# The triangles of the transposed graph attention: select by position in place of products with mask tables

**Profiler page.** How to read it: one execution, slowest core, us unless ns; L and a number is a source line. 1 busy time by engine, 2 the same in 40 slices (tenths; PEclk the granted TensorE clock), 3 DMA queues, 4 the chain that set the end, 5 groups by cost and what they waited for, 6 DMA issues and landing times.

```text
span 1971.8 us, 43646 instructions
## 1 busy us (share of the span) xinstructions
PE 1865.6 (95%) x14656; PEld 1801.9 (91%) x14656; DVE 1629.3 (83%) x5318; ACT 1262.0 (64%) x3612; POOL 756.2 (38%) x778
## 2 busy tenths in 40 slices
PE   4799999999999999999999999999999999999975
PEld 4799999999999999999999999999999999999964
DVE  4568889888888888888888888888888888888865
ACT  3356667666666666666766666666666676666653
POOL 1323443343433434344334343343434433444331
PEclk9899999999999999999999999999999999999975
DMA  4023322233322233332223332223333222333210
GB/s 147 27 73 84 89 62 58 73 89 81 84 69 69 61 84 81 84 89 62 62 69 89 82 84 71 68 61 83 82 84 89 66 59 68 89 81 84 74 48 25
DMA packets 144548, 147.18 MB, mean 75 GB/s; under 512 B 17596, under 2 KB 144328, under 8 KB 144328
## 3 DMA queue, kind: packets, MB, share of 16 engines
q1 hardware_dynamic: 133424, 131.20, 25.0%
q10 hardware_dynamic: 10904, 13.20, 1.9%
HBM read 56.25 MB, written 12.58 MB: 35 GB/s over the span
## 4 chain that ended last, share of the span: by engine, by line
PE 80%; DVE 15%; issue 2%; ACT 2%; POOL 0%; DMA 0%; ACTq 0%; POOLq 0%; DVEq 0%
PE bank_w L369 41%; PE bank_m L369 10%; PE bank_p L512 7%; PE bank_u L369 7%; PE bank_o L369 5%; PE bank_s L369 5%; DVE normed L818 2%; DVE pT_lo L866 2%; DVE masked L860 2%; DVE normed L804 2%; DVE stats_y L821 2%; PE bank_t L386 1%; PE bank_u L451 1%; PE bank_t L397 1%; PE bank_t L376 1%
## 5 line engine op out<-in xcount | busy, mean ns | idle before, releaser
L659 ACT ACTIVATE prob<-masked,hmin 128x256 f32<-128x256 f32 x768 | 383.8, 503 | 67.3 <-DVE hmin L860 60.0
L860 DVE CUSTOM_DVE_ANT_0 masked<-bank_s,bias_adj 128x256 f32<-128x256 f32 x768 | 292.2, 418 | 63.5 <-PE bank_s L369 60.8
L666 ACT ACTIVATE pT_hi<-bank_p 128x512 f16<-128x512 f32 x384 | 227.8, 593 | 95.3 <-PE bank_p L512 76.9
L866 DVE TENSOR_TENSOR pT_lo<-bank_p,pT_hi 128x512 f16<-128x512 f32 x384 | 262.2, 683 | 12.7 <-ACT pT_hi L666 10.8
L512 PE MATMUL bank_p<-ident,prob 128*128 128x128 f32 x1536 | 242.7, 282 | 23.3 <-DVE pT_lo L866 22.6
L606 ACT ACTIVATE hlrh<-bank_w 128x384 fp32r<-128x384 f32 x256 | 120.8, 484 | 160.2 <-PE bank_w L369 160.2
L958 POOL TENSOR_SCALAR v_rest<-adj_in 128x512 f32<-128x512 f32 x32 | 62.1, 1939 | 398.7 <-issue 398.1
L512 PEld LDWEIGHTS bank_p<-ident,prob 128*128 128x128 f32 x1536 | 178.6, 144 | 36.3 <-issue 29.3
L369 PE MATMUL bank_w<-w_graph0h,hT_ach 128*128 128x384 f32 x576 | 203.8, 354 | 7.3 <-DVE w_graph0l L718 7.1
L369 PE MATMUL bank_w<-w_graph1h,hT_bh 128*128 128x384 f32 x576 | 200.7, 348 | 0.0
L369 PE MATMUL bank_w<-w_graph0l,hT_ach 128*128 128x384 f32 x576 | 195.6, 340 | 0.0
(11 more groups left out here) (200 smaller groups left out, 5880.9 us busy)
## 6 DMA issues: line engine op xcount, KB each, us to landing
x_in<-in_x SPq DMA_DIRECT2D x64, 384.0 KB, 3.2
adj_in<-in_adj SPq DMA_DIRECT2D x96, 256.0 KB, 3.3
q_st<-qk_hi SPq DMA_DIRECT2D x256, 96.0 KB, 2.2
k_st<-qk_hi SPq DMA_DIRECT2D x256, 96.0 KB, 2.3
q_st<-qk_lo SPq DMA_DIRECT2D x128, 96.0 KB, 2.2
k_st<-qk_lo SPq DMA_DIRECT2D x128, 96.0 KB, 2.2
out<-result ACTq DMA_DIRECT2D x32, 384.0 KB, 2.5
prob<-in_L_gnn_Wl SPq DMA_DIRECT2D x2, 192.0 KB, 4.0
```

What stands on the lines that cost most here:

```text
L659: nc.scalar.activation(prob[:, h % 2, i, :], masked[:, i, :], ACT.Exp, bias=hmin[:, i, h:h + 1], scale=-1.0, accum_out=hsum[:, i, HEADS[h] ...
L666: nc.scalar.activation(pT_hi[:, h % 2, :, :].rearrange("p j i -> p (j i)"), bank_p[:, :], ACT.Copy).then_inc(s_pt_hi, 1)
L860: ve.tensor_tensor_reduce(masked[:, i, :], bank_s[:, i * S:(i + 1) * S], bias_adj[:, i, :], -SCALE, BIG, ALU.add, ALU.min, hmin[:, i, h:h ...
L866: ve.tensor_tensor(pT_lo[:, h % 2, :, :].rearrange("p j i -> p (j i)"), bank_p[:, :], pT_hi[:, h % 2, :, :].rearrange("p j i -> p (j i)"), ...
```

**Timings so far.**

- median of three runs: 1975.37 us (1973.06 to 1975.5)
- the profiled execution: 1973.71 us, span 1971.8 us
- TensorE: 1865.6 us busy, 95%
- VectorE: 1629.3 us busy, 83%
- ScalarE: 1262.0 us busy, 64%
- GpSimd: 756.2 us busy, 38%
- mean granted clock of TensorE: 0.977
- the chain that ended last: TensorE 80% of the span, VectorE 15%, ScalarE 2%
- DMA: 147.18 MB moved, mean 75 GB/s

**Computes.**

```python
u = jnp.einsum('bid,bjd->bij', h, h) / temper
a = jax.nn.softmax(u, axis=-1)
delta = a * adjacency_matrix
attn = delta / (jnp.sum(delta, axis=-1, keepdims=True) + 1e-10)
hl = h @ wl.T + b_l; hs = h @ ws.T + b_s; hr = h @ wr.T + b_r
ctx = einsum('bij,bjd->bid', attn * upper, hl) + diag_a[..., None] * hs + einsum('bij,bjd->bid', attn * lower, hr)
o = relu(layernorm(ctx) * g + beta)
```

**Patch.** The two tables mask_up and mask_low, with the memset and the selects that fill them, are gone. In each turn the four products of a 128x256 block with a broadcast table become four selects by position (affine_select): an element is kept where sign x (partition - column) is greater than 0, and is 0 elsewhere. The count of instructions in a turn, their operands otherwise, and the semaphore stay as they are.

```diff
-        mask_up = sb("mask_up", [P, P])
-        mask_low = sb("mask_low", [P, P])
...
-            pe.wait_ge(s_pool_c, 6)
+            pe.wait_ge(s_pool_c, 3)
...
-                dve.wait_ge(s_pool_c, 6)
+                dve.wait_ge(s_pool_c, 3)
...
-            gp.memset(mask_up[:, :], 1.0).then_inc(s_pool_c, 1)
-            pool.wait_ge(s_pool_c, 3)
+            pool.wait_ge(s_pool_c, 2)
             gp.affine_select(out=ident[:, :], in_=ident[:, :], pattern=[[-1, P]], compare_op=ALU.is_equal, fill=0.0,
                              base=0, channel_multiplier=1).then_inc(s_pool_c, 1)
-            gp.affine_select(out=mask_low[:, :], in_=mask_up[:, :], pattern=[[1, P]], compare_op=ALU.is_gt, fill=0.0,
-                             base=0, channel_multiplier=-1).then_inc(s_pool_c, 1)
-            pool.wait_ge(s_pool_c, 5)
-            gp.affine_select(out=mask_up[:, :], in_=mask_up[:, :], pattern=[[-1, P]], compare_op=ALU.is_gt, fill=0.0,
-                             base=0, channel_multiplier=1).then_inc(s_pool_c, 1)
-            pool.wait_ge(s_pool_c, 6)
+            pool.wait_ge(s_pool_c, 3)
...
                 for part in range(2):
                     blocks = attT[part][:, :, :].rearrange("p j (i q) -> p (j i) q", i=NT)[:, 0::3, :]
-                    for dst, keep in ((up, mask_up), (low, mask_low)):
-                        ins = gp.tensor_tensor(dst[part][:, :, :], blocks,
-                                               keep[:, :].unsqueeze(1).to_broadcast([P, NT, P]), ALU.mult)
+                    for dst, sign in ((up, 1), (low, -1)):
+                        ins = gp.affine_select(out=dst[part][:, :, :], in_=blocks, pattern=[[0, NT], [-sign, P]],
+                                               compare_op=ALU.is_gt, fill=0.0, base=0, channel_multiplier=sign)
                 ins.then_inc(s_cut, 1)
```

**Estimate beforehand.** TensorE was taken to bound the kernel; 0.25 us gained to 0.15 us lost in each of 32 iterations gave 8 us less to 5 more, most likely 1 or 2 less: 1973.5 us, range 1965 to 1981.

**Effect.** The kernel takes 1962.69 us (median of five runs, 1962.42 to 1963.18) where it took 1975.37 (five runs, 1972.01 to 1976.53).

A forecast was written before the change was run, and what follows sets the result against it.

The forecast's parts named there:

- TensorE bounds the kernel and doesn't feel the cut directly: Whole kernel: TensorE, busy for 95% of the span, sets the time; none of its waits names GpSimd.
- The size of the relief: GpSimd, all 64 turns: selects of about 490 ns for products of about 742 ns take some 64 us off it.
- The gain comes by the collision with the residual adds: Second turn of each iteration: VectorE's residual adds and GpSimd's cutting take turns; net from 8 us less to 5 more.
- The first add gains 0.25 us: Second turn of each iteration: the first select ends near 1018.65 instead of 1018.9, shortening VectorE's first residual add by 0.25 us.
- The third is running ... when the second add wants to begin, and holds it for up to 0.4 us: Second turn of each iteration: GpSimd's third select, running at about 1019.65, delays VectorE's second residual add up to 0.4 us.
- The set-up saves less than 1 us, hidden behind the weight loads: Set-up of the mask tables: dropping it saves less than 1 us, hidden behind the weight loads.
- The route to the slower side: Second residual add held for a whole select, pT_lo 0.2 us later per iteration: 6.4 us, 1982 us; slower overall 0.20.

**Why the prediction missed.**

**The main cause.** The change makes the kernel 12.7 us faster (1962.69 for 1975.37 us) because the first residual add of each iteration waits less for the GpSimd instruction in flight: 0.64 us instead of 0.98, on the chain that ended last, 30 times. That is 10.2 of the 10.9 us by which the two profiled executions differ; the rest, and the step from there to 12.7, is within the spread of single executions (1972.01 to 1976.53 us before). It is shown from three sides. With the selects only in the turn that meets the adds, the kernel took 1964.0 us; with them only in the other turn, 1972.93, no gain. With the first select stretched to 512 columns, so that the add took 0.88 us, the kernel took 1970.11. And with the old products and tables kept, but timed so that none of them is in flight beside the adds or beside a later two-column step of the norm, it took 1960.29 us, without a single select in the turns. Products that only waited for the adds to be done gave nothing, 1973.67 us: the last of them then held that two-column step for the same 0.43 us that the add had won.

**TensorE bounds the kernel and doesn't feel the cut directly: right.** Its busy time stayed (1865.6 and 1866.0 us) and none of its waits names GpSimd in either trace. The time taken from GpSimd is worth nothing as such: selects in the other turn alone took 41.7 us of busy time off GpSimd and gave no gain. The size of the relief was forecast at 64 us and was 86.9, for the selects took 0.41 us and not 0.49, and two of the four products took 904 and 902 ns in the mean where the forecast had 742 for all.

**The gain comes by the collision with the residual adds: right.** It was named as the one place that remains, and it is where the whole steady gain arose: 0.32 us in each iteration by the starts of the adds, beside 0.34 us that the first add became shorter.

**The first add gains 0.25 us: the size was off.** The select was estimated at 490 ns for 256 columns, by taking a one-column memset of 98 ns as the fixed part. It took 0.41 us, and the next instruction of GpSimd starts 0.36 us after it, as the records of two neighbours overlap. GpSimd went on 0.18 us after the add began and not 0.26, and the add gained 0.34 us.

**"The third is running ... when the second add wants to begin, and holds it for up to 0.4 us": this step failed, and with it the sum.** It set a loss against the gain and brought the forecast down to 1 or 2 us. The selects sit closer together than estimated, so at 1012.65, when the second add begins, the third select (begun at 1012.36) has only about 0.1 us left: its record ends at 1012.77, and the fourth begins at 1012.72. The second add took 0.54 us, the same as before. It wasn't held at all, and the first add's gain stood undiminished. In numbers: the adds gave 30 x 0.34 = 10.2 us, and the forecast booked 1 or 2. Without this term the forecast's own 32 x 0.25 = 8 us would have given 1967.4 us; what is missing from there is the size of the first add's gain and the spread of single executions.

The step was a coin toss written down as a term. Whether the third select still has time left at that moment turned on about 0.1 us, and its length was an estimate from another size. By the forecast's own numbers there were two outcomes, 8 us gained or 5 lost; the 1 or 2 us between them was neither.

**"The set-up saves less than 1 us, hidden behind the weight loads": nothing speaks against it.** The first residual add starts 1.5 us earlier after the change (84.71 for 86.22 us), but kernels that keep the tables and their set-up reach it between 84.37 and 88.07 us, and those without between 84.60 and 86.40. No run isolates the set-up; if it saves anything, the spread hides it.

**The route to the slower side** (the second add held for a whole select) did not occur, for the same reason.

The Trainium skill, "SBUF — State Buffer", section "Who interferes with whom", says that a VectorE instruction with two SBUF inputs contends with a GpSimd instruction that reads SBUF, and that the port pair which the two share is an exclusive lock. The traces agree for the triangles: behind a product, a long and a short select that had 0.49, 0.40 and 0.18 us left the add took 0.98, 0.88 and 0.64 us, and a two-column step was held for 0.43 us behind a product. That a one-input select blocks the add as a product does fits it as well. They don't agree for every GpSimd instruction, and there the measurement decides. A scaling of the adjacency (128x512, one tensor input in SBUF) runs for 2.00 us beside three two-column steps of another norm, each with two SBUF inputs. Here are the rows of one iteration before the change:

```profile
1036.31 2.00 POOL L960 TENSOR_SCALAR bias_adj<-adj_in,beta_col 128x512 f32<-128x512 f32 x1
1036.34 0.16 DVE L787 TENSOR_TENSOR rstd_a<-y_a,inv_s_a 128x2 f32<-128x2 f32 x1
1036.54 0.48 DVE L789 SCALAR_TENSOR_TENSOR tmp_a<-tmp_a,y_a 128x2 f32<-128x2 f32 x1
1037.05 0.16 DVE L790 SCALAR_TENSOR_TENSOR rstd_a<-tmp_a,rstd_a 128x2 f32<-128x2 f32 x1
```

One step takes 0.48 us, though 1.77 us of the scaling are left, and the steps before and after it take 0.16. So this instruction doesn't hold VectorE to its end. Why it holds the middle step and not the others stays open.

**What to carry to other kernels.**

A GpSimd instruction far off the critical path can still cost time if it is in flight when VectorE issues one with two SBUF inputs on that path. For the products and selects here the price was what was left of them at that moment, so length and position both counted, and the total load didn't; for the scaling of 2.00 us it was 0.32 us of the 1.77 left. Look for such pairs in the timeline (a VectorE instruction with a mean well above its minimum, as 766 ns against 539 here) and first try to move the GpSimd work, in pieces short enough for the gaps: it gave 13.8 us here, where a cheaper instruction gave 12.7. The search finds one more here, which no run touches: the middle step above (tmp_a, L789) took 0.48 us instead of 0.16 in 29 of the 32 iterations before the change, on the chain that ended last, and it stays so in every kernel of this case. When a forecast turns on which of two instructions is issued first by a tenth of a microsecond, give both outcomes a chance instead of adding them up.

**What the runs showed of the hardware that was not expected.**

- A small instruction can pay as much as a large one: tmp_y, 128x2, went from 151 to 565 ns in the mean when it met a product on GpSimd, while its data is less than a hundredth of the add's.
- A select by position on GpSimd took 0.29 us for 128 columns, 0.41 for 256 and 0.65 for 512, about 0.9 ns a column; the product with a table took 0.74 for 256. The Trainium skill, "GPSIMD Engine Reference", section "Elementwise — side-by-side cycle accounting", puts the two-input tensor_tensor at about 2.6 cycles an element and a short body (k up to 2, in its terms) at 1.03. The traces agree in the direction: 0.41 against 0.74 us for the same columns, each with its fixed part.
- Two selects in a row start 0.36 us apart although each record is 0.41 us long; products start 0.70 apart with 0.74. Which of the two ends VectorE's wait these rows don't tell: what is left of the add's time is as constant counted from the next start (0.46 to 0.49 us) as from the end of the record (0.41 to 0.42).
